# Four graph layers on one core: how the second attention's parts find buffers, and where ScalarE's roots and takes stand

**Profile.** How to read it: one execution, slowest core, us unless ns; L and a number is a source line. 1 busy time by engine, 2 the same in 40 slices (tenths; PEclk the granted TensorE clock), 3 DMA queues, 4 the chain that set the end, 5 groups by cost and what they waited for, 6 DMA issues and landing times.

```text
span 1722.2 us, 24776 instructions
## 1 busy us (share of the span) xinstructions
PE 1487.3 (86%) x10173; PEld 1153.1 (67%) x10173; DVE 1119.8 (65%) x1937; ACT 798.9 (46%) x1237; POOL 135.1 (8%) x124
## 2 busy tenths in 40 slices
PE   6999795999910058899999999999999999999998
PEld 6844584855800057757868678686786867867877
DVE  6759997527999996655564655646556465565661
ACT  5747731338995433443443444434444344434220
POOL 6810000110000061000000000000000000000001
PEclk9999897999955569899999999999999999999999
DMA  9620002510010044035153351534515345196000
GB/s 327 227 78 1 0 1 74 171 49 1 0 33 0 0 158 166 1 73 103 28 107 62 74 103 28 108 62 74 104 26 107 63 74 100 37 200 149 0 7 27
DMA packets 275695, 129.32 MB, mean 75 GB/s; under 512 B 249550, under 2 KB 261312, under 8 KB 275580
## 3 DMA queue, kind: packets, MB, share of 16 engines
q1 hardware_dynamic: 275580, 127.73, 31.9%
HBM read 42.69 MB, written 23.73 MB: 39 GB/s over the span
## 4 chain that ended last, share of the span: by engine, by line
PE 70%; DVE 16%; ACT 9%; issue 2%; DMA 1%; POOL 1%; SPq 0%; DVEq 0%; POOLq 0%; ACTq 0%
PE psum L804 29%; PE psum L870 18%; PE psum L612 9%; ACT psum L1029 6%; DVE slot_p L1438 5%; PE psum L712 5%; PE psum L618 3%; DVE slot_p L1491 2%; DVE small L1494 2%; PE psum L687 2%; DVE slot_a L1547 1%; PE psum L720 1%; DMA slot_b<-in_adj 1%; PE psum L672 1%; POOL slot_x L582 1%
## 5 line engine op out<-in xcount | busy, mean ns | idle before, releaser
L870 PE MATMUL psum<-slot_h,slot_p 128*128 128x256 f16 (+2 forms) x2904 | 330.6, 273 | 0.6 <-DVE slot_x L1805 0.6
L804 PE MATMUL psum<-slot_k,slot_v 128*128 128x512 f16 (+2 forms) x1584 | 318.0, 355 | 12.7 <-DVE slot_b L1796 6.9
L870 PEld LDWEIGHTS psum<-slot_h,slot_p 128*128 128x128 f16 (+2 forms) x2904 | 286.0, 99 | 35.5 <-DVE slot_x L1805 0.9
L804 PEld LDWEIGHTS psum<-slot_k,slot_v 128*128 128x128 f16 (+1 forms) x1584 | 156.8, 99 | 156.3 <-DVE slot_b L1796 8.2
L1224 ACT ACTIVATE psum<-psum,small 128x1354 f32<-128x1354 f32 (+1 forms) x88 | 119.9, 1362 | 271.8 <-DVE small L1781 271.8
L1438 DVE SCALAR_TENSOR_TENSOR slot_p<-slot_b,small 128x1354 f32<-128x1354 f32 x126 | 196.7, 1626 | 2.7 <-DVE small L1430 2.7
L804 PE MATMUL psum<-slot_t,slot_b 128*128 128x170 f16 x2304 | 176.3, 238 | 2.5 <-DVE slot_t L1749 2.5
L804 PEld LDWEIGHTS psum<-slot_t,slot_b 128*128 128x128 f16 x2304 | 173.7, 98 | 3.2 <-DVE slot_t L1749 2.8
L1029 ACT ACTIVATE psum<-slot_b,small 128x1354 f32<-128x1354 f32 (+1 forms) x122 | 167.9, 1376 | 2.8 <-DVEq L1433 2.8
L1777 DVE CUSTOM_DVE_ANT_0 psum<-psum,slot_a 128x1354 f32<-128x1354 f32 (+1 forms) x88 | 138.3, 1571 | 37.3 <-PE psum L804 37.3
L739 PE MATMUL psum<-ident,small 128*1 128x128 f32 x2 | 0.6, 322 | 128.9 <-DVE small L1532 128.9
(11 more groups left out here) (231 smaller groups left out, 2322.9 us busy)
## 6 DMA issues: line engine op xcount, KB each, us to landing
slot_a<-bias SPq DMA_DIRECT2D x10, 677.0 KB
slot_b<-adj_transposed SPq DMA_DIRECT2D x10, 677.0 KB, 5.0
slot_b<-weight_parts SPq DMA_DIRECT2D x12, 512.0 KB, 4.8
slot_b<-in_adj SPq DMA_DIRECT2D x2, 2708.0 KB, 13.5
bias<-slot_u SPq DMA_DIRECT2D x8, 677.0 KB, 6.0
adj_transposed<-slot_a SPq DMA_DIRECT2D x2, 2560.0 KB
weight_parts<-slot_k SPq DMA_DIRECT2D x12, 256.0 KB, 2.8
weight_parts<-slot_r SPq DMA_DIRECT2D x12, 256.0 KB, 2.2
```

Source lines behind the costliest of these rows:

```text
L804: last = nc.tensor.matmul(dst, lhs(pl), rhs(pr), start=(first and n == 0 and m == 0), stop=(final and n == len(pieces) - 1 and m == len(PA ...
L870: last = nc.tensor.matmul(dst, pT2[n % 2][0:ROWS[k], part, k, 0:ROWS[i]], vw[0:ROWS[k], other, k, :], start=(part == HI and k == 0 and oth ...
```

**Starting point.**

| | us |
|---|---|
| time, median of 3 runs (1724.47 to 1727.23) | 1725.64 |
| the profiled execution: time / span | 1723.99 / 1722.2 |
| PE busy | 1487.3 (86%) |
| DVE busy | 1119.8 (65%) |
| ACT busy | 798.9 (46%) |
| POOL busy | 135.1 (8%) |

**Reference program.**

```python
def _adj_from_feats(Xa, W1, W2, W3):
    logits = (Xa @ W1) @ W2 @ (Xa @ W3).T / TAU
    idx = jnp.argsort(-logits, axis=1)
    vals = jnp.take_along_axis(logits, idx, axis=1)
    csum = jnp.cumsum(jax.nn.softmax(vals, axis=1), axis=1)
    k_i = jnp.sum(csum < P_NUC, axis=1) + 1          # P_NUC = 0.9
    ...                                              # keep the k_i largest of each row
    masked = jnp.where(keep, logits, -jnp.inf)
    return jax.nn.softmax(masked, axis=1)

for s in range(STEPS):
    A = _adj_from_feats(Xa, W1, W2, W3)
    Xf = Rf @ Xf
    Xb = Rb @ Xb
    Xa = A @ Xa
    Z = Z + (Xf @ U1[s] + Xb @ U2[s] + Xa @ U3[s])
Y = X + Z
mu = Y.mean(axis=-1, keepdims=True)
var = Y.var(axis=-1, keepdims=True)
return (Y - mu) / jnp.sqrt(var + LN_EPS) * gamma + beta
```

**Patch.** A part of the third series is put into one of eight buffers of `cols_homes`, in turn, and waits for the one addition that emptied it: that of the second series' part there, or, from the ninth part on, that of the third series' part eight places earlier; before, these parts shared four buffers (`rings`), and the first of them waited for all eleven additions of the second series. In the search of each step the root for the next turn stands behind the last pass of a turn and not ahead of the first. In the second search ScalarE takes one product behind the passes of each turn, and the eleventh after the last turn; before, it took one after every second tile's passes until all eleven were taken. In the second attention the first group's two roots stand at tiles 8 and 9 and not at 6 and 8, with its rows and the second group's first root behind them at tile 9.

```diff
         def part_home(n):
-            return cols_homes[n - T] if n // T == 1 else rings[:, n % 4, :]
+            return rings[:, n % 4, :] if n < T else cols_homes[n - T if n < 2 * T else (n - 2 * T) % 8]
+
+        def adds_before(n):
+
+            if n < T:
+                return T + n - 3 if n >= 4 else 0
+            if n < 2 * T:
+                return 2 * T if n == T else 0
+            return n + 1 if n < 2 * T + 8 else T + n - 7
...
                 n = parts[0]
                 parts[0] += 1
-                if n in (T, 2 * T):
-                    act.wait_ge(s_y_add, T + n)
-                if n // T != 1 and n % T >= 4:
-                    act.wait_ge(s_y_add, T + n - 3)
+                if adds_before(n):
+                    act.wait_ge(s_y_add, adds_before(n))
                 nc.scalar.activation(part_home(n)[0:r, :], src, ACT.Copy, scale=scale).then_inc(s_part, 1)
...
             for i in range(FAST[0]):
                 act.wait_ge(s_cand[0], i + 1)
-                if i + 1 < FAST[0]:
-                    halved_ratio(0, i + 1)
                 for n in range(T - MINE[0]):
                     for m in range(2):
                         share_pass(0, i, n, m)
                         due = rows_due(i, n, m)
+                        if (n, m) == (T - MINE[0] - 1, 1) and i + 1 < FAST[0]:
+                            halved_ratio(0, i + 1)
                         for n_row in range(rows_taken, due):
                             take_rows(n_row)
...
-                    elif t == 6:
-                        norm_std(GROUPS[0])
                     elif t == 8:
                         norm_std(GROUPS[0])
+                    elif t == 9:
+                        norm_std(GROUPS[0])
                         norm_rows(GROUPS[0])
-                    elif t == 9:
                         norm_std(GROUPS[1])
...
-            cols_taken = T
             for i in range(FAST[1]):
                 act.wait_ge(s_cand[1], i + 1)
-                if i + 1 < FAST[1]:
-                    halved_ratio(1, i + 1)
                 for n in range(T - MINE[1]):
                     for m in range(2):
                         share_pass(1, i, n, m)
-                    if n % 2:
-                        if cols_taken < 2 * T:
-                            take_cols(cols_taken)
-                            cols_taken += 1
+                if i + 1 < FAST[1]:
+                    halved_ratio(1, i + 1)
+                take_cols(T + i)
+            take_cols(2 * T - 1)
```

**After the run.** The kernel now needs 0.79% less time.

| | before | after |
|---|---|---|
| time, median of 4 runs, us | 1725.61 (1724.47 to 1727.23) | 1712.4 (1711.44 to 1713.15) |
| the profiled execution: time / span, us | 1723.99 / 1722.2 | 1713.15 / 1711.3 |
| PE / DVE / ACT / POOL busy, us | 1487.3 / 1119.8 / 798.9 / 135.1 | 1503.5 / 1123.3 / 799.7 / 139.1 |

The ratio of the times is 0.9921, 95% interval 0.991 to 0.9933: 13.2 us faster. No engine does less work; the busy times have even grown, TensorE's by 16 us, which lie in the second search and lengthen nothing there. What went is waiting.

A forecast was written before the change was run, and what follows sets the result against it. ScalarE's passes bound the second search's turns; in the second attention its waits held TensorE, then flags and normalisations would set the end. 1725.6 - 3.1 (search) - 12.4 (attention) was printed as 1710.2 us; predicted 1710, between 1706 and 1716.

The forecast's parts named there:

- The search's term: Second threshold search: six takes (2.2 us) and part of nine roots move behind ScalarE's last pass, 3.1 us together.
- The first step's search: First threshold search: limited by VectorE, so nothing was counted for it.
- The second attention's term: Second attention: ScalarE's 16.89 and 10.72 us waits close; of about 18 us on TensorE's chain, 12.4 us return.
- The way to the other side: Thinly loaded TensorE stays at lower clock, products 7 us not 4.9; 20 us lost, near 1732 us; slower 0.02.

**Why the prediction was right, and which term of its sum was off.**

The forecast was 1710 us, between 1706 and 1716; the time is 1712.4 us after 1725.6 us. Direction, places and causes held. One of two terms was too large. (The terms as printed, 1725.6 - 3.1 - 12.4, add up to 1710.1 us, not 1710.2.)

**The main cause** is the second attention, where ScalarE held two whole row tiles back while TensorE waited: 16.89 us for all eleven additions of the second series, and 10.72 us for a variance that VectorE makes only after its last row tile. The change closes the first and leaves 0.18 us of the second, and the stage from the end of the search to the last normalised rows falls from 162.48 to 151.83 us: 10.65 of the 13.2 us. Closing the first wait alone gave only 6.13 us in that stage (7.4 us by the time), because the root at tile 6 then waited 11.87 us in place of 10.72. Putting the roots later alone gave 4.22 us (4.4 us by the time), with the 16.9 us wait still there.

**The search's term held.** The forecast took 2.2 us for six takes that moved behind the passes and 0.9 us for nine roots, 3.1 us together. The search fell from 127.84 to 124.75 us, 3.09 us, and with only the searches' roots and takes moved to the same 124.75 us. What moved fits into the time in which VectorE makes the next candidates, and VectorE did not become the limit: it was idle for 0.40 us in a turn, for ScalarE's last pass, as forecast.

**The first step's search** was to give nothing, as VectorE limits it, and its turns kept their length of about 13.5 us.

**The second attention's term was too large**: 12.4 us were forecast, 10.65 us came. In this stage VectorE makes seven row tiles, then counts over the last four and sets flags from the counts; a small product of TensorE, the flag product, gathers the flags, and VectorE reads it before it goes on to the eighth tile. The forecast saw rightly that of some 18 us on TensorE's chain (8.09 and 5.73 us of idle time and the slower products behind them) not all would return, that TensorE would run into VectorE's flags (the flag product waits 3.15 us there, against about 2.5 forecast), and that the chain of normalisations would then set the end. What it mis-sized is how much that chain moves forward. It gave its 12.4 us as one number, so which step of its walk was too long is not on record; the traces show where the 10.65 us came from. Counted from TensorE's first transposes of the second attention, the eighth row tile begins 5.9 us earlier than before (48.78 us behind them before, 42.90 us after). The first group's variance is ready 5.5 us earlier. The remaining 5.2 us are idle time that went out of the normalisations: what VectorE waits for ScalarE's roots there, by the table of waits (us in total, times, longest), first before and then after:

```profile
DVE small L1310 <- ACT small L931: 6.7, 5, 3.2
```

```profile
DVE small L1312 <- ACT small L939: 1.2, 4, 0.4
```

Before, those roots stood behind takes that waited for late products. On the way to the eighth tile two things hold VectorE back that the forecast does not name. These are the rows of before, timeline of TensorE (first transposes, flag product) and then of VectorE (count, reading of the flag, eighth tile):

```profile
611.65 2.61 PE L720 MATMUL psum<-ident,slot_b 128*128 128x128 f32 x11 [4.14 <-DVE slot_b L1669]
...
658.39 0.27 PE L739 MATMUL psum<-ident,small 128*1 128x128 f32 x1
```

```profile
635.97 12.80 DVE L1547 TENSOR_TENSOR_SCAN slot_a<-small,slot_k 128x1354 f16<-128x1354 f32 x4
...
658.77 0.28 DVE L1594 TENSOR_REDUCE small<-psum 1x1 f32<-1x128 f32 x1 [6.84 <-PE psum L739]
...
660.43 1.57 DVE L1669 SCALAR_TENSOR_TENSOR slot_b<-slot_a,slot_b 128x1354 f32<-128x1354 f16 x1 [1.21 <-issue]
```

After, the timeline of TensorE has the first transposes, and the chain of waits the rest:

```profile
610.70 2.61 PE L728 MATMUL psum<-ident,slot_b 128*128 128x128 f32 x11 [4.14 <-DVE slot_b L1671]
```

```profile
635.12 13.23 DVE slot_a L1549 x4
...
648.99 0.59 DVE small L1579
...
650.37 1.55 DVE slot_a L1555
...
651.94 0.29 DVE small L1596
...
653.60 1.59 DVE slot_b L1671 x2
```

The first is contention. The third series now comes earlier, so that GpSimd adds without a pause beside VectorE's last count (L1549, 635.1 us), where before it stood still for 2.95 us: by the timelines the count took 13.30 us in place of 12.80, and the small operation L1579 0.58 us in place of 0.17. So the flags came 0.93 us later, counted from the first transposes; the forecast had taken them at 650.39 us of the trace before. GpSimd pays more than VectorE:

```profile
635.39 13.47 POOL L590 TENSOR_TENSOR slot_x<-slot_x,slot_u 128x256 f32<-128x256 f32 x4
648.82 0.72 POOL L590 TENSOR_TENSOR slot_x<-slot_x,slot_r 128x256 f32<-128x256 f32 x1
```

The timeline shows four additions in 13.47 us beside the count, and the next, beside small operations, in 0.72 us. The second is an operation of 1.55 us on the eighth row tile (L1555) that VectorE makes ahead of reading the flag (L1596). Before, VectorE had ended it and then still waited 6.84 us for the flag product, so it cost nothing. After, the reading comes 1.43 us behind the start of the flag product (651.94 and 650.51 us), in place of 0.38 us before (658.77 and 658.39 us): about 1.05 us of the operation now delay the chain, an estimate from these rows. The two make about 2.0 us, near the 1.75 us by which the term was too large; that the forecast left out just these is argued and not shown. Reading the flag ahead of that operation was not tried.

That additions cost VectorE time there was seen by taking the second series' away; the 0.93 us of the third's was read from the traces alone. With the whole change and the second series added during the search, the second attention's stage fell by another 2.91 us, to 148.92 us, and the count took 12.05 us. The time did not fall, 1713.63 us, since the same additions then delayed one small copy in every turn of the search, from 176 to 659 ns. The Trainium skill's page "SBUF — State Buffer" says, under "SBUF: two separate sides", that VectorE and GpSimd share one pair of ports under an exclusive lock: of a VectorE operation with two SBUF inputs and a GpSimd operation that reads SBUF, whichever starts first holds the pair for its whole instruction. The trace agrees: in the search such a copy of 0.18 us, begun 0.09 us after the start of a 0.72 us addition, ended 0.03 us after that addition.

**The way to the other side**, that a thinly loaded TensorE would stay at its lower clock and lose 20 us and more, did not come in the second attention. The granted clock was 1.00 from 635 to 668 us, and every product behind the first took 4.9 to 5.0 us. The slower clock had come with the pauses: before, the products behind 8.09 and 5.73 us of idle time took 7.04 and 6.86 us. In the second search it did come, off the chain of waits. With one take per turn TensorE now pauses 3.9 to 6.6 us in each, the granted clock behind such a pause is 0.50 (441 to 443 us; before, 1.00 from 443 to 448 us), the 22 matmuls of a product that took 4.9 us take 5.5 to 6.7 us, and TensorE's busy time from 414 to 542 us grew from 63.03 to 80.57 us. The turns are shorter all the same, as they wait for VectorE and ScalarE.

**What to carry to other kernels.**

Where one engine works in order for several others, look at each of its waits for what comes behind it in the queue: a wait for all of a series where one would do, or a small root placed ahead of large takes, holds up work that has nothing to do with it. Two such holds in a row must both go: with only the first gone, the second grew from 10.72 to 11.87 us and kept nearly half of the gain. To size the gain, walk the next limiting engine, operation by operation, from the point where it is released: what it had done while it waited can be on its chain afterwards (here about 1 us of an operation of 1.55 us).

**What had not been expected.**

Where GpSimd's additions stand beside VectorE was worth more than expected, on both sides: an addition of 0.72 us took about 3.4 us beside VectorE's counts (four in 13.47 us), and an operation of VectorE on 128 x 11 numbers took 659 ns in place of 176 ns. The place that looked free, with VectorE idle 0.40 us behind its tiles in every turn, was not: the trace shows each addition released by ScalarE's take, and that take now ends during the small operations in which VectorE makes the next candidates.
